# One gather of 60 feature rows per node and tile instead of two of 30, with ScalarE's shifts moved to the head of its round

## The diff under test

Both halves lie in one buffer of 60 rows per node, filled by one gather per tile from the node's first edge on. That gather is issued after granule 0 of the next tile, and waits for the first half's sum (`blk_used[0]`) and for ScalarE's `xown` of the tile before (`own_done`). ScalarE, which shifted the first half of tile i at the end of round i, now shifts both halves of tile i-1 from the head of round i on. VectorE takes the first half's maximum after the one-hot matrices of the round instead of before them. The masks are computed against one first row per node; the last nodes' first row is limited to E-60.

```diff
-        brow = sb("brow", [P, NR, NT + 1], u32)
-        bnow = sb("bnow", [P, NR], u32)
+        brow = sb("brow", [P, NT + 1], u32)
+        bnow = sb("bnow", [P, 1], u32)
...
-        xblk = [sb(f"xblk{r}", [P, K, F], f32) for r in range(NR)]
+        xblk2 = sb("xblk", [P, NR * K, F], f32)
+        xblk = [xblk2[:, r * K:(r + 1) * K, :] for r in range(NR)]
...
-            def gather_blocks(r, f):
+            def gather_blocks(f):
                 if first(f):
-                    pool.wait_ge(bidx, 2)
+                    pool.wait_ge(bidx, 1)
                     pool.wait_ge(zeroed, 2)
                 else:
-                    pool.wait_ge(blk_used[r], f)
+                    pool.wait_ge(blk_used[0], f)
+                    pool.wait_ge(own_done, f)
                 alone(pool)
-                pool.indirect_dma_start(xblk[r][:, :, :].rearrange("p k f -> p (k f)"), None, edge,
-                                        bass.IndirectOffsetOnAxis(ap=bnow[:, r:r + 1], axis=0),
-                                        bounds_check=blk_limit, oob_is_err=False).then_inc(blk_in[r], 16)
+                pool.indirect_dma_start(xblk2[:, :, :].rearrange("p k f -> p (k f)"), None, edge,
+                                        bass.IndirectOffsetOnAxis(ap=bnow[:, 0:1], axis=0),
+                                        bounds_check=blk_limit, oob_is_err=False).then_inc(blk_in, 16)
...
             for i in range(NT):
                 for q in range(GPT):
-                    if q == GPT // 2 and i >= 1:
-                        gather_blocks(1, i - 1)
                     granule(i * GPT + q)
-                gather_blocks(0, i)
-            gather_blocks(1, NT - 1)
+                    if q == 0 and i >= 1:
+                        gather_blocks(i - 1)
+            gather_blocks(NT - 1)
...
@@ ScalarE, round i
+                both(0, 0)
+                both(0, 1)
                 if B:
                     stage_B(i - 2, 0)
                     stage_B(i - 2, 1)
-                second(0)
-                second(1)
+                both(0, 2)
+                both(0, 3)
+                both(1, 0)
+                both(1, 1)
                 if T:
                     stage_h(i - 1, i - 1)
-                second(2)
+                both(1, 2)
                 if B:
                     stage_B(i - 2, 2)
-                second(3)
+                both(1, 3)
...
-                next_first(0)
-                next_first(1)
-                if B:
                     stage_D(i - 2, 0)
-                next_first(2)
-                if B:
                     stage_D(i - 2, 1)
-                next_first(3)
...
@@ VectorE, round i
                 if T:
                     sum_halves(i - 1)
-                    block_max(i - 1, 0)
                 if units:
                     relative(i)
                     for k in range(KP):
                         one_hot(i, k)
                 if T:
+                    block_max(i - 1, 0)
                     block_own(i - 1, 0)
                     block_sum(i - 1, 0)
```

More of the change, by code:

```diff
@@ L237, in build @@
         bidx = sem("bidx")
-        blk_in = [sem("blk_in0"), sem("blk_in1")]
+        blk_in = sem("blk_in")
         blk_used = [sem("blk_used0"), sem("blk_used1")]
@@ L439, in _ @@
             blk_limit = pool.alloc_register("block_limit")
-            pool.reg_mov(blk_limit, E - K)
-            def gather_blocks(r, f):
+            pool.reg_mov(blk_limit, E - NR * K)
+            def gather_blocks(f):
                 if first(f):
-                    pool.wait_ge(bidx, 2)
+                    pool.wait_ge(bidx, 1)
                     pool.wait_ge(zeroed, 2)
                 else:
-                    pool.wait_ge(blk_used[r], f)
+                    pool.wait_ge(blk_used[0], f)
+                    pool.wait_ge(own_done, f)
                 alone(pool)
-                pool.indirect_dma_start(xblk[r][:, :, :].rearrange("p k f -> p (k f)"), None, edge,
-                                        bass.IndirectOffsetOnAxis(ap=bnow[:, r:r + 1], axis=0),
-                                        bounds_check=blk_limit, oob_is_err=False).then_inc(blk_in[r], 16)
+                pool.indirect_dma_start(xblk2[:, :, :].rearrange("p k f -> p (k f)"), None, edge,
+                                        bass.IndirectOffsetOnAxis(ap=bnow[:, 0:1], axis=0),
+                                        bounds_check=blk_limit, oob_is_err=False).then_inc(blk_in, 16)
             def granule(u):
@@ L487, in _ @@
                 pool.wait_ge(blk_used[0], NT)
+                pool.wait_ge(own_done, NT)
                 pool.indirect_dma_start(xblk[0][:, :, :].rearrange("p k f -> p (k f)"), None, edge,
@@ L552, in shift_block @@
                     act.wait_ge(mask_ready, 2 * n + r + 1)
-                    act.wait_ge(blk_in[r], 16 * (n + 1))
+                    act.wait_ge(blk_in, 16 * (n + 1))
                     if not (first(n) and r == 0):
@@ L639, in body, with both @@
             def body(i, units, T, B, E_):
-                def second(q):
+                def both(r, q):
                     if T:
-                        shift_block(i - 1, 1, q)
+                        shift_block(i - 1, r, q)
                 def own(q):
@@ L646, in own @@
                         own_part(i - 1, 1, q)
-                def next_first(q):
-                    if units:
-                        shift_block(i, 0, q)
+                both(0, 0)
+                both(0, 1)
                 if B:
@@ L1085, in _ @@
             pro(reduce(fl[:, 7:8], prev_n[:, 0:NCB - 1], AX.X, ALU.max))
+            s, far = start[:, 0:NT], rcnt_tmp
+            pro(ts(browf, s, float(E - NR * K), None, ALU.min))
             for r in range(NR):
[L1087 to L1097, removed]
+                pro(stt(blo[:, r, :], s, -float(K * r), browf, ALU.add, ALU.subtract))
+                pro(stt(bhi[:, r, :], end[:, :], -float(K * r), browf, ALU.add, ALU.subtract))
+            pro(tt(far, s, end[:, :], ALU.is_ge))
+            pro(stt(browf, far, FAR, browf, ALU.mult, ALU.add))
+            pro(copy(brow[:, 0:NT], browf))
+            pro(nc.vector.memset(brow[:, NT:NT + 1], 0))
+            copy(bnow[:, :], brow[:, 0:1]).then_inc(bidx, 1)
             dve.wait_ge(mcnt_T, 1)
@@ L1149, in block_sum @@
             def block_sum(n, r):
-                copy(bnow[:, r:r + 1], tile_of(brow[:, r, :], n + 1))
+                if r == 0:
+                    copy(bnow[:, :], tile_of(brow, n + 1))
                 own = xblk[r][:, :, :].rearrange("p k f -> p f k") if r == 0 else xownT
```

## What the kernel has to compute

```python
h = jnp.maximum(_ln(x), 0.0)
agg = segment_sum(h[src], dst, N)                          # x 6250 x 256
g = relu(agg @ W_rel + b_rel + h @ W_root)                 # 512 wide
i, f, g_, o = split(g @ W_ih.T + b_ih + b_hh, 4)
x = x + (sigmoid(o) * tanh(sigmoid(i) * tanh(g_))) @ W_fc + b_fc

h = jnp.maximum(_ln(x), 0.0)
out1 = segment_sum(edge_attr, dst, N)                      # edge_attr 200000 x 96
out2 = where(cnt > 0, segment_max(edge_attr, dst, N), 0)
out3 = out1 / maximum(cnt, 1)
z = relu(concat([h, out1, out2, out3, u[0]]) @ W1 + b1) @ W2 + b2
x = x + (z + h)
```

## The kernel as it stood

| | |
|---|---|
| median of 3 runs | 2278.9 us (2278.59 to 2279.18) |
| the profiled execution's own time | 2280.76 us |
| its span | 2278.9 us |
| granted TensorE clock, mean | 0.949 |
| busy: PE, PEld | 1967.9 us (86%), 1752.1 us (77%) |
| busy: DVE, ACT, POOL | 1691.0 us (74%), 1684.2 us (74%), 1622.7 us (71%) |
| chain that ended last | POOL 47%, issue 21%, DVE 10%, ACT 9%, PE 7%, DMA 4% |
| software DMA queue | 89136 packets, 319.65 MB, 44.7% of 16 engines |
| mean busy per 43 us between 1177 and 1349 us | PE 38.89, DVE 32.31, ACT 33.51, POOL 32.64 us |

### Profiler output for the unedited kernel

One profiled execution on the slowest core, in us unless ns is written; L12 is line 12 of the kernel. 1 busy time (PEld: TensorE's weight loads), 2 busy tenths in 40 slices (PEclk: granted clock), 3 DMA queues, 4 the chain that ended last, 5 costly groups with the idle time before them and its releaser, 6 DMA issues.

```text
span 2278.9 us, 45616 instructions
## 1 busy us (share of the span) xinstructions
PE 1967.9 (86%) x13766; PEld 1752.1 (77%) x13767; DVE 1691.0 (74%) x2666; ACT 1684.2 (74%) x5987; POOL 1622.7 (71%) x1689
## 2 busy tenths in 40 slices
PE   1447989989989989989989989989998989989987
PEld 1426878878778888878878878878887878878887
DVE  6976777777777777777777777777777777777773
ACT  3247778788688788788778778778778778778782
POOL 3677777777777777777777777777777777777720
PEclk8768999999999999999999999999999999999998
DMA  7745545545545555545555445455445455455420
GB/s 218 235 144 169 163 149 173 161 155 173 163 153 174 161 155 172 159 154 174 158 154 175 155 155 176 153 159 174 152 154 179 151 163 175 147 162 175 150 83 8
DMA packets 133194, 362.42 MB, mean 159 GB/s; under 512 B 34235, under 2 KB 70523, under 8 KB 123195
## 3 DMA queue, kind: packets, MB, share of 16 engines
q0 software_dynamic: 89136, 319.65, 44.7%
q1 hardware_dynamic: 36893, 35.57, 5.0%
q10 hardware_dynamic: 7120, 6.71, 0.9%
HBM read 378.79 MB, written 12.85 MB: 172 GB/s over the span
## 4 chain that ended last, share of the span: by engine, by line
POOL 47%; issue 21%; DVE 10%; ACT 9%; PE 7%; DMA 4%; SPq 0%; DVEq 0%; POOLq 0%; ACTq 0%
POOL rows L461 44%; ACT xneg L558 6%; DMA xblk<-in_edge,bnow 4%; PE pB L711 4%; POOL xblk L450 3%; ACT xown L572 2%; DVE part L1152 2%; DVE hot L1129 1%; PE pF L711 1%; PE acc L711 1%; DVE xblk L1147 1%; DVE st L959 1%; DVE zT L1021 1%; ACT zT L635 1%; DVE gio L1011 1%
## 5 line engine op out<-in xcount | busy, mean ns | idle before, releaser
L461 POOL DMA_INDIRECT rows<-hsplit,sidxT x1563 | 1489.4, 953 | 480.9 <-issue 468.7
L558 ACT ACTIVATE xneg<-xblk,neg 128x96 f32<-128x96 f32 x2940 | 840.8, 467 | 322.7 <-DMA xblk<-in_edge,bnow 237.4
L711 PEld LDWEIGHTS pB<-h1T,Wih 128*128 128x128 f32 x4704 | 588.7, 206 | 42.2 <-issue 31.4
L711 PE MATMUL pB<-h1T,Wih 128*128 128x128 f32 x4704 | 598.9, 290 | 17.6 <-issue 14.0
L711 PE MATMUL acc<-rows,hot 128*128 x1764 | 422.1, 385 | 44.2 <-DMA rows<-hsplit,sidxT 30.7
L572 ACT ACTIVATE xown<-xblk,mask 128x96 f32<-128x96 f32 x1470 | 409.1, 462 | 0.0
L1143 DVE TENSOR_REDUCE part<-xneg 128x96 f32<-128x2880 f32 x98 | 309.0, 3153 | 90.0 <-ACT xneg L558 79.2
L711 PEld LDWEIGHTS acc<-rows,hot 128*128 128x128 f16 x1764 | 241.0, 138 | 166.3 <-issue 58.1
L711 PE MATMUL pB<-featT,W1e 96*128 96x128 f32 x2352 | 281.5, 277 | 0.2 <-ACT featT L513 0.2
L711 PEld LDWEIGHTS pB<-featT,W1e 96*128 96x128 f32 x2352 | 277.1, 194 | 5.4 <-ACT featT L513 0.4
L604 ACT ACTIVATE gio<-pB,gb 128x128 f32<-128x128 f32 x588 | 171.5, 362 | 141.9 <-PE pB L711 141.6
(11 more groups left out here) (191 smaller groups left out, 1837.3 us busy)
## 6 DMA issues: line engine op xcount, KB each, us to landing
rows<-hsplit,sidxT POOLq DMA_INDIRECT x1563, 2.7
xa<-in_x SPq DMA_DIRECT2D x49, 128.0 KB, 2.6
xf<-in_x SPq DMA_DIRECT2D x49, 128.0 KB
out<-ob SPq DMA_DIRECT2D x49, 128.0 KB
rows<-in_x SPq DMA_DIRECT2D x6, 896.0 KB, 8.1
Wih<-in_wih SPq DMA_DIRECT2D x3, 1024.0 KB, 9.4
hsplit<-W1h ACTq DMA_DIRECT2D x2, 896.0 KB, 6.9
hsplit<-W ACTq DMA_DIRECT2D x2, 896.0 KB, 4.1
```

What stands on the lines that cost most here:

```text
L461: pool.indirect_dma_start(rows[:, (u * GR + j) % RC, :], None, hsplit, bass.IndirectOffsetOnAxis(ap=sidxT[:, u * GR + j:u * GR + j + 1], a ...
L558: last = nc.scalar.activation(xnegT[:, :, k], xblk[r][:, k, :], ACT.Identity, bias=neg[:, r, k:k + 1])
L711: return nc.tensor.matmul(o, l, r, start=a, stop=b)
```

## On the chip

Slower: a run takes 20.0% more time than it did.

| | before | after |
|---|---|---|
| median | 2279.04 us (4 runs) | 2735.19 us (4 runs, 2732.91 to 2738.94) |
| ratio to before, 95% interval | 1 | 1.200 (1.198 to 1.202) |
| profiled execution: own time, span | 2280.76, 2278.9 us | 2733.8, 2732.0 us |
| granted TensorE clock, mean | 0.949 | 0.881 |

The kernel became 20% slower, 456 us. No engine has more work to do: from the page of after, the busy times, the chain, and the groups that answer to the earlier trace rows.

A forecast was written before the change was run, and what follows sets the result against it. The prediction took a ring of ScalarE's xown, gather landing and next shifts as the bound: 46 us plus about 3 us waiting for gate matmuls, a 49 us round, 275 us more over 46 rounds; 2550 us, between 2420 and 2680.

The forecast's parts named there:

- the ring: ScalarE's xown, the single gather's landing, ScalarE's next shifts: each waits for the one before; terms sum to 46 us.
- GpSimd's stream bounds the kernel before, at 43.0 us a tile: Before the change, GpSimd's gathers set the round: 32 row gathers make 40.3 us and two feature gathers 2.6.
- The change takes about 1.3 us of GpSimd per tile, 62 us in all: On GpSimd, one gather fewer per tile saves 62 us in all, if GpSimd stays the bound, which was not expected.
- The landing takes 11.5 us: Merged gather's 2.95 MB landing, estimated from 2.7 us for 0.13 MB and about 7 us for 1.47 MB.
- The rows behind the gather are late, and ScalarE waits about 3 us for the gate matmuls: TensorE starts 5.6 us of gate matmuls only after the landing; ScalarE waits about 3 us near its round's head.
- 6 us a round in 46 rounds, 275 us: Whole kernel: a round of 49 us, 6 more than before, adds 275 us over 46 rounds.
- my other terms: In the ring: three ScalarE passes at 8.4 us, VectorE's 3.15 us maximum, about 6 us of gate and copy stages.
- The other side: Landing in 7 to 8 us, ring under GpSimd's 41.6 us, about 2220 us; faster by over 0.2% given 0.09.

## Review

### Why the prediction was wrong: the ring was right, its wait for TensorE was half of what it is

**The main cause of the measured outcome.** The kernel became 456 us slower (2279.0 to 2735.2 us, ratio 1.200 with an interval of 1.198 to 1.202), and 310 us of it come from where the 60-row gather stands in GpSimd's stream: the row gathers that TensorE's last aggregation piece of the tile needs are issued right behind it. Issued after it they land in 7.9 us instead of 2.7; TensorE stands idle for 5.4 us, runs the piece at a granted clock of 0.50 (nine matmuls in 4.05 instead of 2.10 us), and the gate matmuls behind it hold ScalarE up for 4.3 to 4.9 and then 1.8 us. With the gather issued after those rows, and nothing else changed, the kernel took 2425.5 us. With the rows issued after the same wait for ScalarE but ahead of the gather, TensorE's last piece ran in 2.10 us without waiting for them: it is the 2.95 MB in the queue that delays them, and hardly GpSimd's standing still, which by an estimate from the trace of the changed kernel makes 0.5 of the 5.4 us (the last of the row gathers was issued at 1228.0 us, lands in 2.7 us by itself, and TensorE was free at 1230.3 us). With the second half's rows left out of the gather, which halves its bytes, the kernel took 2500.2 us.

**The rest, 145 us,** is 3.0 us per round that stay with the rows out of the way. The new order of ScalarE and VectorE, put into the kernel before with its two gathers, took 2360.5 us, 80 us more: ScalarE's round came to 44.4 us with a wait of 4.1 us for the MLP matmuls and one of 3.3 us for the first half's maximum. The further 65 us are what the merging adds on top of that order. The one gather is issued only once ScalarE has finished with both halves, and lands some 11 us later; of that ScalarE's other stages cover all but 2.4 us. With the rows out of the way, issuing it 5.0 us later made each round 5.3 us longer, so this ring sets the round.

Step by step:

- *GpSimd's stream bounds the kernel before, at 43.0 us a tile.* It fits the trace of before; it can't be read from the time of the change, which never let GpSimd be the bound again.
- *The change takes about 1.3 us of GpSimd per tile, 62 us in all.* GpSimd's busy time fell by 55 us and one issue gap per tile went with it; a gather of 60 rows takes GpSimd 1.00 us like one of 30. The saving is real and worth nothing: GpSimd then stands still for 544.5 us in all ahead of the gather.
- *A ring closes: end of xown (ScalarE's masked copy of the second half), issue, landing, three passes of ScalarE.* Right. The timeline of the changed kernel, from one end of `xown` to the next, gives 0.8 us to the issue, 11.0 to ScalarE's first shift, 4.5 for two parts of it, 4.3 waiting, 3.4 for two gate stages with 1.8 of waiting in them, 3.9 for the other two parts, 3.3 for the maximum and 21.8 to the end of `xown`: 53.0 us. The round before it has 52.4, and the mean over nine rounds is 52.2 us.
- *The landing takes 11.5 us.* Measured 10.6 us to the landing, 11.0 us until ScalarE goes on. The Trainium skill, "DMA: Bandwidth & Descriptors", section "Anatomy of one DMA — SWDGE (gpsimd) path", fits a DMA with 2.0 us plus its bytes at 436 GB/s; by that I would estimate 8.8 us for 2.95 MB, and the trace has 10.6, with the row gathers' traffic beside it.
- *The rows behind the gather are late, and ScalarE waits about 3 us for the gate matmuls.* This is the step that failed, by its size. The mechanism was named, but the term should have been 6.1 to 6.7 us. I had TensorE start on the gate matmuls at the landing. In fact the last of the rows land 1.4 us after it, TensorE starts on the last aggregation piece 1.7 us after ScalarE has started on its shifts, and the piece (4.05 us, at half the clock) and the gate matmuls are then done one behind the other. I had put the piece and the time from the landing to its start at nothing. On the queue, the Trainium skill, same page, section "Two DMAs through the same engine are not ordered", says that within one queue of one DMA engine descriptors start in order, though they need not end so. The trace fits this: the first of the four row gathers, issued 1.3 us after the merged one, took 9.2 us and landed 0.5 us ahead of it, and the last, issued 5.1 us after it, took 7.4 us and landed 1.4 us behind it. On the clock: in the 5.4 us without matmuls the granted clock fell to 0.79 on average, and the next 4.1 us had 0.50. The Trainium skill, "TensorE: Matmul & The Clock Gate", section "What's actually happening", says that the throttled state is the default and activity releases it. The trace shows both levels: 1.00 (2.4 GHz) while TensorE was busy before the idle stretch, and 0.50 (1.2 GHz) on the piece after it.
- *The wake-up of GpSimd* was left out of the sum: 0.8 us a round from the end of `xown` to the issue.
- *6 us a round in 46 rounds, 275 us.* Measured 9.3 us a round, and 48 rounds fit the total (9.35 us in 48 rounds are 449 of 456 us). With 6.1 to 6.7 us for the gate matmuls, and issue and landing as measured (11.8 us together), my other terms (25 us of passes, 3.15 us of maximum, about 6 us of other stages) give a round of 52 to 53 us. The measured mean is 52.2 us, and the time that comes of it lies outside the range that I gave.
- *The other side: a landing in 7 to 8 us, and 2220 us.* It didn't come. Even with the second half's bytes left out the kernel took 2500.2 us, so a faster landing alone wouldn't have saved the change.

**What I had not foreseen:** the order and the merging are not separate prices. The new order costs 80 us with two gathers. With one gather and the rows first it saves 196 us (2425.5 against 2621.8 us), as it puts the MLP stages into the landing. And the rows' place, worth 310 us with the new order, is worth nothing with the old (2617.5 and 2621.8 us), where TensorE waits for those stages instead.

### What to carry to other kernels

- Before two transfers into two buffers are made one, look at when each buffer comes free: the merged one waits for the last reader of all of it, and its whole landing moves behind that. The issue it saves counts only as long as the issuing engine is still the bound.
- In this kernel's one software DMA queue the big gather delayed the small ones issued behind it (7.9 us to land instead of 2.7). Ask which of those someone needs first, and issue them ahead of it; here that was one line and 310 us.
- In a sum of a ring write each wait of the other engines down with its own row, the clock after an idle stretch included; three sums of a round made for this case, for the change and for two kernels with the merged gather and the old order, named only the passes and one or two waits and came out 3 us or more too short (49 us for 52.2, and 46 to 47 for 50.0 twice).

### What the runs showed of the hardware that was not expected

- A gather of 23 KB per partition costs GpSimd 1.004 us (median), one of 11.5 KB 1.005 us, and a row gather of 1 KB 0.95 us: the issue hardly depends on the bytes.
- Row gathers of 0.13 MB that land in 2.7 us by themselves took 7.9 us right behind one of 2.95 MB (median of four). They don't all end behind it: the first landed 0.5 us ahead of the big one.
- TensorE's clock falls within an idle stretch of 5.4 us that comes once in 52 us, and costs about 2 us on the next nine matmuls (4.05 instead of 2.10 us). Over the whole run it reads as a mean of 0.881 instead of 0.949. A second dip of each round isn't new: after an idle stretch of 4.85 us (2.95 before) the next 4.5 us had 0.67, and 0.68 before.
